# Second buffers for the attention features, and the next tile's one-hots in four pieces between the attention tiles

## The chip, the cores and the metric

One NeuronCore of a Trainium2 chip runs the whole program. The metric is the device time of one execution in microseconds. The kernel is written engine by engine: TensorE (PE), VectorE (DVE), ScalarE (ACT), GpSimd (POOL) and SyncE (SP) each have their own instruction stream, in order, and meet through semaphores.

## The reference, cut to what matters

A graph block over 6250 nodes of width 256 with 100,000 edges, sorted by destination. Three branches: mean aggregation over the edges, linear attention, and a mixture of experts over the sum.

```python
xn = layernorm(x)
# gnn: gather by source, sum by destination, divide by the degree
Wh = xn @ W + b
h = segment_sum(Wh[src], dst) / max(deg, 1)
# mix: linear attention over all nodes, 8 heads of 32
q, k = elu(xn @ wq + bq) + 1, elu(xn @ wk + bk) + 1
kv = einsum('blhd,blhe->bhde', k, v);  k_sum = k.sum(axis=1)
att = (q @ kv) / (q . k_sum + 1e-6) @ wo + bo
x = x + h + att
# ffn: top-1 of 8 experts, capacity 977, hidden 1024
x = x + moe(layernorm(x))
```

## The kernel before

The nodes are 49 tiles of 128. A first part (up to 244 us) normalises x, writes a table of its rows to HBM, and sums keys by values. Then the main loop runs over steps t = 0 to 50, one for each node tile, and the same `step` stands in each engine's stream.

Aggregation. The edges are chunks of 128, four chunks are a group (`G = 4`). GpSimd gathers the source rows of a group by four indirect DMAs (`gather`, line 612) into a ring of seven groups (`RQ = 7`), and goes on once TensorE has released a slot (semaphore `slots`, line 609). VectorE makes one-hots of a chunk's destinations against the node ids of the tile: `early(t + 1)` (line 1489) makes those of the first four groups of the next tile in one operation of 128 x 2048, `one_hot` (line 1463) makes each further group's, 128 x 512, once TensorE is done with its buffer. The four buffers are the tile `onehot`. TensorE opens the sums of the next tile at the end of step t (`sum_start`, two matmuls, lines 999 and 1000), waits for `oh_ready` (`sum_ready`), and adds group by group (`sum_rest`, `add`: four matmuls of line 972 and one of line 975, which counts degrees). Tile 1 has twelve groups, tile 10 six, the last ones three.

Attention. Steps 0 to 9 carry it for all 49 tiles: three pairs of tiles in steps 0 to 4 (`SIX = 5`), two pairs in steps 5 to 8, one pair and the last tile in step 9 (`T0 = 10`). For tile b, TensorE does the query of tile b+1 (`query`, line 1038), the divisor of b (`divisor`, line 1048, reads qf), the mixing and output projection of b-1 (`mixed`, lines 1065 to 1067, reads qn), and the transposes that spread the divisors of b (`spread`, line 1056, reads qn). ScalarE does Relu of the next query (line 735, into qr), the copy of the reciprocal divisors into qn over the heads (line 752), and Exp of the next query (line 735, into qe). VectorE does the divisor and reciprocal (lines 1541 and 1543, `rden`), the residual of b-1 (`keep`, lines 1530 and 1532, reads pY and a row load), the product of qf and the spread divisors (line 1550, writes qn), and the features of the next tile (`queries`, line 1522, writes qf). There is one qn and one qf. So ScalarE waits for the mixing of b-1 before its copy of b:

```python
a.wait_ge(S["rd_ok"], b + 1)
a.sem_inc(S["act_hold"], 1)
if not isinstance(b, int) or b >= 1:
    a.wait_ge(S["at_ps"], b)
    a.sem_inc(S["act_hold"], 1)
```

and VectorE waits for its own product (`qn_ok`) before it writes the next qf.

Order of a step with attention. TensorE: projection of the sums of t-1 and the counts, attention pairs, transposes of the sums of t (`turn_sums`, line 1136), opening and adding of tile t+1. VectorE: late one-hots of t, degrees (line 1566, waits for the last group), placing of t-2, `combine` (line 1584), attention pairs, `next_tile` (the early one-hots of t+1 and the register load of the ends of t+2), output row of t-1, residual, routing. SyncE loads the residual rows of x two tiles ahead (line 379) and one expert's second weights, 1 MB, per step (line 449). From step 10 on there is no attention; a step then does one expert job.

`y` (three rows of 128 x 256) is used by the expert part (`post`) alone, from step 11 on.

## Time and profile before

| | us |
|---|---|
| median of 3 runs | 1596.01 |
| the runs | 1574.16, 1596.01, 1596.28 |
| the profiled execution | 1592.81 |
| its span, first to last instruction | 1591.1 |
| steps 0 to 9 (line 1566 of tile 0 to that of tile 10) | 487.6 |
| steps 10 to 47 | 716.2 |

The profile is of one execution. PEclk is the granted clock of TensorE as a share of 2.4 GHz, mean over a stretch; it has the two levels 1.0 and 0.5. Engine rows give start, duration, line and operation, then tile names as out<-in; in brackets the idle time of the engine before it and what ended that. A row with "x8" merges eight instructions.

### The profile page before, as it was taken

The page shows a single profiled execution, that of the slowest core. Times are in us where ns is not written, and L with a number is a line of the kernel's source. Part 1 is how long each engine was busy: PE and PEld are TensorE (multiplying, and loading weights), DVE is VectorE, ACT ScalarE, POOL GpSimd, SP SyncE. Part 2 cuts the span into 40 slices and gives each one's busy share as a digit, 9 for nine tenths or more (in the row PEclk, how much of TensorE's full clock was granted, in tenths as well). Part 3 has the DMA queues.
Part 4 walks back from the last instruction along what each step waited for, and adds up shares of the span by engine and source line. Part 5 has one row for each costly group of instructions (what it writes and reads, how often), then busy time and mean ns, then how long its engine had stood idle before and what let it go on. Part 6 is the DMA issues. An engine that isn't in the chain of part 4 may idle for free.

```text
span 1591.1 us, 34008 instructions
## 1 busy us (share of the span) xinstructions
PE 1225.0 (77%) x5962; PEld 832.1 (52%) x5963; DVE 853.9 (54%) x3172; ACT 558.4 (35%) x1460; POOL 961.5 (60%) x969
## 2 busy tenths in 40 slices
PE   3689768587887777778768778787878788787796
PEld 2466535253454444434445445465556566566795
DVE  6754322233324434446655556577567677677454
ACT  4732212021222223233333334344444454455342
POOL 4547776556465356556767777777777777761111
PEclk9599985667577768788887898899999999999898
DMA  7683333233343234444554555555455555544362
GB/s 227 181 265 104 103 105 106 74 122 98 93 138 113 62 120 138 122 128 144 160 160 132 161 163 166 159 163 165 159 169 182 170 171 175 164 148 153 118 185 92
DMA packets 141740, 228.99 MB, mean 144 GB/s; under 512 B 29855, under 2 KB 86723, under 8 KB 141618
## 3 DMA queue, kind: packets, MB, share of 16 engines
q0 software_dynamic: 42800, 115.65, 23.6%
q1 hardware_dynamic: 97454, 111.65, 22.8%
q14 instruction: 103, 0.84, 0.2%
q10 hardware_dynamic: 1364, 0.54, 0.1%
q8 instruction: 19, 0.31, 0.1%
HBM read 194.65 MB, written 34.81 MB: 144 GB/s over the span
## 4 chain that ended last, share of the span: by engine, by line
PE 35%; issue 23%; POOL 21%; DVE 8%; DMA 4%; ACT 3%; POOLq 3%; DVEq 2%; SPq 1%; ACTq 0%; PEldq 0%
POOL shared L612 20%; PE pA L972 6%; PE pH L1127 6%; PE pY L1118 5%; PE pQ L1038 4%; PE pY L1067 3%; PE pY L1065 2%; PE pH L1056 2%; PE pH L1048 2%; DVE onehot L1489 1%; DMA shared<-table,idx 1%; ACT shared L752 1%; PE pD L975 1%; PE pX L1095 1%; DMA shared<-in_L_ffn_w_dram 1%
## 5 line engine op out<-in xcount | busy, mean ns | idle before, releaser
L612 POOL DMA_INDIRECT shared<-table,idx x784 | 810.3, 1034 | 414.2 <-issue 248.2
L972 PE MATMUL pA<-shared,onehot 128*128 x976 | 291.1, 427 | 201.8 <-POOLq L589 109.8
L972 PEld LDWEIGHTS pA<-shared,onehot 128*128 x976 | 101.4, 104 | 383.1 <-issue 336.1
L1127 PE MATMUL pH<-shared 128*128 128x128 f32 x1664 | 203.1, 283 | 21.4 <-DMA shared<-in_L_ffn_w_dram 21.4
L1127 PEld LDWEIGHTS pH<-shared 128*128 128x128 f32 x1664 | 201.7, 199 | 26.0 <-DMA shared<-in_L_ffn_w_dram 23.8
L1118 PE MATMUL pY<-w2s,shared 128*128 x832 | 202.2, 398 | 15.8 <-issue 12.8
L1118 PEld LDWEIGHTS pY<-w2s,shared 128*128 128x128 f32 x832 | 161.1, 199 | 41.1 <-issue 20.3
L800 ACT ACTIVATE shared<-pH,b1s 128x128 f32<-128x128 f32 x416 | 118.0, 369 | 106.3 <-PE pH L1127 99.9
L725 ACT ACTIVATE shared<-pA,rdeg 128x256 f32<-128x256 f32 x49 | 23.2, 473 | 365.4 <-DVE rdeg L1578 343.8
L1566 DVE CUSTOM_DVE_ANT_1 pD<-pD,ident 128x512 f32<-128x512 f32 x49 | 34.3, 700 | 169.3 <-PE pD L978 161.8
L549 POOL DMA_INDIRECT out_dram<-shared,jtok x52 | 56.6, 1088 | 111.8 <-issue 111.5
L1489 DVE TENSOR_TENSOR onehot<-node_ids,dst_t 128x2048 f16 (+1 forms) x49 | 112.4, 2294 | 8.7 <-issue 8.1
L975 PE MATMUL pD<-onehot,c 128*128 x244 | 103.1, 423 | 0.0
L735 ACT ACTIVATE shared<-pQ,bqs 128x128 f32<-128x128 f32 x196 | 60.2, 358 | 87.5 <-PE pQ L1038 84.1
L562 POOL DMA_INDIRECT rows<-rows_sb,row_at x49 | 50.1, 1022 | 63.2 <-issue 59.7
L1038 PE MATMUL pQ<-xts,wqs 128*128 (+1 forms) x392 | 76.1, 354 | 6.9 <-ACT shared L735 5.7
L1463 DVE TENSOR_TENSOR onehot<-node_ids,dst_t 128x512 f32 (+1 forms) x65 | 45.1, 694 | 59.0 <-PE pD L975 40.4
L1095 PE MATMUL pX<-wgs,shared 128*128 128x264 f32 x196 | 70.3, 492 | 7.4 <-issue 5.6
L1038 PEld LDWEIGHTS pQ<-xts,wqs 128*128 128x128 f32 x392 | 65.7, 253 | 19.1 <-issue 18.7
L1530 DVE TENSOR_TENSOR xts<-pY,shared 128x256 f32 (+1 forms) x49 | 20.8, 425 | 86.4 <-PE pY L1067 85.2
L1679 DVE SCALAR_TENSOR_TENSOR shared<-pY,shared 128x256 f32<-128x256 f32 x52 | 25.2, 484 | 73.2 <-ACT shared L786 58.7
L765 ACT ACT_TABLE_LOAD x49 | 62.9, 1283 | 0.9
(277 smaller groups left out, 1850.9 us busy)
## 6 DMA issues: line engine op xcount, KB each, us to landing
shared<-in_L_ffn_w_dram SPq DMA_DIRECT2D x104, 512.0 KB
shared<-table,idx POOLq DMA_INDIRECT x784
w2s<-in_L_ffn_w_dram SPq DMA_DIRECT2D x8, 1024.0 KB
rows<-rows_sb SPq DMA_DIRECT2D x7, 1040.0 KB, 14.6
shared<-rows SPq DMA_DIRECT2D x52, 130.0 KB
shared<-in_L_ffn_b_dram SPq DMA_DIRECT2D x52, 128.0 KB
shared<-in_x_dram SPq DMA_DIRECT2D x12, 512.0 KB, 9.0
table<-w2s SPq DMA_DIRECT2D x12, 512.0 KB, 3.4
```

Source lines behind the costliest of these rows:

```text
L549: g.indirect_dma_start(out[:, :], bass.IndirectOffsetOnAxis(ap=jtok[:, b:b + 1], axis=0), fin[:, b, :], None, bounds_check=N - 1, oob_is_e ...
L612: g.indirect_dma_start(gathered[:, s * G + j, :], None, table[:, :], bass.IndirectOffsetOnAxis(ap=idx[:, q * G + j:q * G + j + 1], axis=0) ...
L735: ins = a.activation(out_[:, k * P:(k + 1) * P], pQ[:, k * P:(k + 1) * P], f, bias=bqs[:, k:k + 1])
L765: a.activation(sd[:, 0:1], sc[:, 1:2], ACT.Sqrt, bias=eps[:, 0:1]).then_inc(S["sd_ok"], 1)
L800: ins = a.activation(hs[:, h * FC // 2 + c, :], ph[:, c * P:(c + 1) * P], ACT.Relu, bias=b1s[:, bass.ds(e * FC + h * FC // 2 + c, 1)])
L972: m = pe.matmul(pA[:, :], onehot[:, n % OQ, j, :], groups[:, f % RQ, j, :], start=False, stop=stop)
L975: m = pe.matmul(pD[:, :], ones16, onehot[:, n % OQ, :, :].rearrange("p g n -> p (g n)"), start=False, stop=False)
L1038: ins = pe.matmul(pQ[:, m * P:(m + 1) * P], wqs[:, k, m * P:(m + 1) * P], xts[:, bass.ds(t, 1), k, :].rearrange("p t n -> p (t n)"), start ...
L1095: ins = pe.matmul(pX[:, 0:GW], st[:, m * P:(m + 1) * P], wgs[:, m, :], start=(m == 0), stop=(m == DK - 1))
L1118: ins = pe.matmul(pY[:, 0:D], hs[:, c, :], w2s[:, bass.ds(e * FC * D + c * D, D)], start=(c == 0), stop=(c == FC - 1))
L1127: ins = pe.matmul((pH0, pH1)[h][:, c * P:(c + 1) * P], w1b[:, h, k, c * P:(c + 1) * P], xjt[:, k * P:(k + 1) * P], start=(k == 0), stop=(k ...
L1489: v.tensor_tensor(onehot[:, :, :, :].rearrange("p q g n -> p (q g) n"), nodes_of(t).rearrange("p (a n) -> p a n", a=1).broadcast_to([P, EA ...
```

## The change

`qn` and `qf` get a second buffer each, in the rows 1 and 2 of `y`; the parity of the tile in its pair selects the buffer. ScalarE's wait for `at_ps` and VectorE's wait for `qn_ok` are gone. On VectorE the features of the next tile stand ahead of the product of this one, and its wait for its own `qf_ok` is gone. The early one-hots of tile t+1 are made by four operations of 128 x 512 (`early_part`), one behind each of the first four attention tiles of the step; in step 9 the first behind the first tile and three behind the second. The loop over pairs on VectorE is written out.

```diff
--- before.py
+++ after.py
@@ -300,6 +300,8 @@
             else:
                 eng.wait_ge(S["ln_xv"], i * HALF_B + j - HALF_B + 1)
 
+        qn_of, qf_of = (qn, y[:, 1, :]), (qf, y[:, 2, :])
+
         def attended(t):
 
             return xts[:, bass.ds(t, 1), :, :].rearrange("p t k n -> p (t k n)")
@@ -735,7 +737,7 @@
                     ins = a.activation(out_[:, k * P:(k + 1) * P], pQ[:, k * P:(k + 1) * P], f, bias=bqs[:, k:k + 1])
                 return ins
 
-            def attend(b):
+            def attend(b, par):
 
                 more = not isinstance(b, int) or b + 1 < NT
                 if more:
@@ -745,19 +747,16 @@
                     query_part(qr, ACT.Relu)
                 a.wait_ge(S["rd_ok"], b + 1)
                 a.sem_inc(S["act_hold"], 1)
-                if not isinstance(b, int) or b >= 1:
-                    a.wait_ge(S["at_ps"], b)
-                    a.sem_inc(S["act_hold"], 1)
                 each = rden[:, :].rearrange("p (h a) -> p h a", a=1).broadcast_to([P, HEADS, HD])
-                a.activation(qn.rearrange("p (h d) -> p h d", h=HEADS), each, ACT.Copy).then_inc(S["dn_ok"], 1)
+                a.activation(qn_of[par].rearrange("p (h d) -> p h d", h=HEADS), each, ACT.Copy).then_inc(S["dn_ok"], 1)
                 if more:
                     query_part(qe, ACT.Exp).then_inc(S["qe_ok"], 1)
 
             def attend_pairs(lo, hi):
 
                 with a.Fori(lo, hi) as i:
-                    attend(2 * i)
-                    attend(2 * i + 1)
+                    attend(2 * i, 0)
+                    attend(2 * i + 1, 1)
 
             def deviation(t):
 
@@ -810,13 +809,13 @@
                     count_on(t)
                 if pairs:
                     if isinstance(t, int) and t == 0:
-                        attend(0)
-                        attend(1)
+                        attend(0, 0)
+                        attend(1, 1)
                         attend_pairs(1, pairs[1])
                     else:
                         attend_pairs(*pairs)
                     if isinstance(t, int) and t == T0 - 1:
-                        attend(NT - 1)
+                        attend(NT - 1, 0)
                 if turn:
                     job_rows(t - T0 + 1)
                 if inner or 1 <= t <= NT:
@@ -1040,49 +1039,49 @@
                                             start=(k == 0), stop=(k == DK - 1))
                     return ins
 
-                def divisor(t):
+                def divisor(t, par):
 
                     pe.wait_ge(S["qf_ok"], t + 1)
                     pe.sem_inc(S["pe_hold"], 1)
                     for m in range(DK):
-                        ins = pe.matmul(pH0[:, 0:HEADS], qf[:, m * P:(m + 1) * P], ks[:, m, :], start=(m == 0), stop=(m == DK - 1))
+                        ins = pe.matmul(pH0[:, 0:HEADS], qf_of[par][:, m * P:(m + 1) * P], ks[:, m, :], start=(m == 0), stop=(m == DK - 1))
                     ins.then_inc(S["den_ps"], 1)
 
-                def spread(t):
+                def spread(t, par):
 
                     pe.wait_ge(S["dn_ok"], t + 1)
                     pe.sem_inc(S["pe_hold"], 1)
                     for m in range(DK):
-                        ins = pe.transpose(pH1[:, m * P:(m + 1) * P], qn[:, m * P:(m + 1) * P], ident[:, :])
+                        ins = pe.transpose(pH1[:, m * P:(m + 1) * P], qn_of[par][:, m * P:(m + 1) * P], ident[:, :])
                     ins.then_inc(S["rx_ps"], 1)
 
-                def mixed(t):
+                def mixed(t, par):
 
                     pe.wait_ge(S["qn_ok"], t + 1)
                     pe.sem_inc(S["pe_hold"], 1)
                     pe.wait_ge(S["at_ok"], t + 1)
                     pe.sem_inc(S["pe_hold"], 1)
-                    pe.matmul(pY[:, 0:GW], qn[:, 0:P], ms[:, 0, :], start=True, stop=False)
+                    pe.matmul(pY[:, 0:GW], qn_of[par][:, 0:P], ms[:, 0, :], start=True, stop=False)
                     pe.matmul(pY[:, 0:D], two16[:, :], bo16[:, :], start=False, stop=False)
-                    pe.matmul(pY[:, 0:GW], qn[:, P:D], ms[:, 1, :], start=False, stop=True).then_inc(S["at_ps"], 1)
-
-                def attend(b):
+                    pe.matmul(pY[:, 0:GW], qn_of[par][:, P:D], ms[:, 1, :], start=False, stop=True).then_inc(S["at_ps"], 1)
+
+                def attend(b, par):
 
                     inner = not isinstance(b, int)
                     if inner or b + 1 < NT:
                         pe.wait_ge(S["qe_ok"], b + 1)
                         pe.sem_inc(S["pe_hold"], 1)
                         query(b + 1).then_inc(S["q_ps"], 1)
-                    divisor(b)
+                    divisor(b, par)
                     if inner or b >= 1:
-                        mixed(b - 1)
-                    spread(b)
+                        mixed(b - 1, 1 - par)
+                    spread(b, par)
 
                 def attend_pairs(lo, hi):
 
                     with pe.Fori(lo, hi) as i:
-                        attend(2 * i)
-                        attend(2 * i + 1)
+                        attend(2 * i, 0)
+                        attend(2 * i + 1, 1)
 
                 def project_sum(t):
 
@@ -1157,14 +1156,14 @@
                         ins.then_inc(S["px_ps"], 1)
                     if pairs:
                         if isinstance(t, int) and t == 0:
-                            attend(0)
-                            attend(1)
+                            attend(0, 0)
+                            attend(1, 1)
                             attend_pairs(1, pairs[1])
                         else:
                             attend_pairs(*pairs)
                         if isinstance(t, int) and t == T0 - 1:
-                            attend(NT - 1)
-                            mixed(NT - 1)
+                            attend(NT - 1, 0)
+                            mixed(NT - 1, 0)
                             pe.wait_ge(S["at_ok"], NT + 1)
                     if out_:
                         expert(t - T0 - 1)
@@ -1491,6 +1490,16 @@
                                     dst_t[:, bass.ds(ch % EQ * G, EARLY * G)].rearrange("p (g a) -> p g a", a=1).broadcast_to([P, EARLY * G, P]),
                                     ALU.is_equal).then_inc(S["oh_ready"], 1)
 
+                def early_part(t, q):
+
+                    ch = v.snap(first_r)
+                    ins = v.tensor_tensor(onehot[:, q, :, :],
+                                          nodes_of(t).rearrange("p (a n) -> p a n", a=1).broadcast_to([P, G, P]),
+                                          dst_t[:, bass.ds(ch % EQ * G + q * G, G)].rearrange("p (g a) -> p g a", a=1).broadcast_to([P, G, P]),
+                                          ALU.is_equal)
+                    if q == EARLY - 1:
+                        ins.then_inc(S["oh_ready"], 1)
+
                 def some():
 
                     mid, end = v.snap(mid_r), v.snap(end_r)
@@ -1512,14 +1521,11 @@
                     if not isinstance(t, int) or t + 2 < NT:
                         load_ends(t + 2)
 
-                def queries(t):
-
-                    if not isinstance(t, int) or t > 0:
-                        v.wait_ge(S["qn_ok"], t)
-                        hold(v, "dve_hold")
+                def queries(t, par):
+
                     v.wait_ge(S["qe_ok"], t + 1)
                     hold(v, "dve_hold")
-                    v.scalar_tensor_tensor(qf, qe, 1.0, qr, ALU.min, ALU.add).then_inc(S["qf_ok"], 1)
+                    v.scalar_tensor_tensor(qf_of[par], qe, 1.0, qr, ALU.min, ALU.add).then_inc(S["qf_ok"], 1)
 
                 def keep(t, landed_at, par):
 
@@ -1543,19 +1549,11 @@
                     v.reciprocal(rden[:, :], rden[:, :]).then_inc(S["rd_ok"], 1)
                     if inner or t >= 1:
                         keep(t - 1, i * 16 + 16 if par else i * 16, 1 - par)
-                    v.wait_ge(S["qf_ok"], t + 1)
-                    hold(v, "dve_hold")
+                    if inner or t + 1 < NT:
+                        queries(t + 1, 1 - par)
                     v.wait_ge(S["rx_ps"], t + 1)
                     hold(v, "dve_hold")
-                    v.tensor_tensor(qn, qf, pH1[:, 0:D], ALU.mult).then_inc(S["qn_ok"], 1)
-                    if inner or t + 1 < NT:
-                        queries(t + 1)
-
-                def attend_pairs(lo, hi):
-
-                    with v.Fori(lo, hi) as i:
-                        attend(i, 0)
-                        attend(i, 1)
+                    v.tensor_tensor(qn_of[par], qf_of[par], pH1[:, 0:D], ALU.mult).then_inc(S["qn_ok"], 1)
 
                 def degrees(t, more):
 
@@ -1691,7 +1689,7 @@
                     v.tensor_copy(jtok[:, bass.ds(j % FB, 1)], jrow[:, j % JB, C_TOK:C_TOK + 1])
                     v.tensor_tensor(fin[:, j % FB, :], yc, jrow[:, j % JB, 0:D], ALU.add).then_inc(S["fin_ok"], 1)
 
-                def step(t, planned=True, job=True, pairs=None):
+                def step(t, planned=True, job=True, pairs=None, three=True):
 
                     inner = not isinstance(t, int)
                     if inner or t < NT:
@@ -1701,16 +1699,27 @@
                         if inner or t >= 2:
                             place(t - 2)
                         combine(t)
-                        if not inner and t == 0:
-                            attend(0, 0)
-                            attend(0, 1)
-                            attend_pairs(1, pairs[1])
-                        else:
-                            attend_pairs(*pairs)
-                        if not inner and t == T0 - 1:
+                        lo, hi = pairs
+                        last_pairs = not inner and t == T0 - 1
+                        attend(lo, 0)
+                        early_part(t + 1, 0)
+                        attend(lo, 1)
+                        early_part(t + 1, 1)
+                        if last_pairs:
+                            early_part(t + 1, 2)
+                            early_part(t + 1, 3)
                             attend((NT - 1) // 2, 0)
                             keep(NT - 1, (NT - 1) // 2 * 16 + 16, 0)
-                    if inner or t + 1 < NT:
+                        else:
+                            attend(lo + 1, 0)
+                            early_part(t + 1, 2)
+                            attend(lo + 1, 1)
+                            early_part(t + 1, 3)
+                            if three:
+                                attend(lo + 2, 0)
+                                attend(lo + 2, 1)
+                        load_ends(t + 2)
+                    elif inner or t + 1 < NT:
                         next_tile(t)
                     if not pairs and (inner or t < NT):
                         combine(t)
@@ -1778,16 +1787,16 @@
                 v.sem_inc(S["at_ok"], 1)
 
                 c(v.tensor_scalar(rows_sb[:, RB - 1, C_TOK:C_TOK + 1], chunk_id[:, 0:1], float(-P), None, ALU.add))
-                queries(0)
+                queries(0, 0)
                 some()
                 step(0, False, False, (0, 3))
                 step(1, False, False, (3, 6))
                 with v.Fori(2, SIX) as t:
                     step(t, False, False, (3 * t, 3 * t + 3))
                 with v.Fori(SIX, T0 - LEAD) as t:
-                    step(t, False, False, (2 * t + SIX, 2 * t + (SIX + 2)))
+                    step(t, False, False, (2 * t + SIX, 2 * t + (SIX + 2)), False)
                 with v.Fori(T0 - LEAD, T0 - 1) as t:
-                    step(t, True, False, (2 * t + SIX, 2 * t + (SIX + 2)))
+                    step(t, True, False, (2 * t + SIX, 2 * t + (SIX + 2)), False)
                 step(T0 - 1, True, False, (2 * (T0 - 1) + SIX, (NT - 1) // 2))
                 step(T0, True, False)
                 with v.Fori(T0 + 1, NT - 1) as t:
```

## Rows read from the trace of the kernel before

**Rows 1.** Windows, steps 0 to 9: us, busy (count) by engine, PEclk, DMA share, GB/s.

```profile
244.80:732.40 487.60, 373.03 (x1420) 206.25 (x1419) 187.57 (x627) 116.97 (x326) 271.54 (x285) 0.71 0.37 110
```

**Rows 2.** Waits of GpSimd from 244 to 735 us: sum, times, longest.

```profile
POOL shared L612 <- PE pA L972: 126.3, 11, 19.1
```

**Rows 3.** Windows: attention of steps 0, 1, 5, 6, 8 and 9, and sum of all ten.

```profile
247.19:281.99 34.80, 29.67 (x99) 19.12 (x99) 9.36 (x34) 9.05 (x30) 18.28 (x19) 0.55 0.32 91
323.32:356.69 33.37, 28.22 (x104) 17.68 (x102) 9.86 (x35) 9.71 (x30) 16.88 (x19) 0.64 0.41 125
...
553.93:575.45 21.52, 17.54 (x61) 10.99 (x61) 6.42 (x24) 6.44 (x19) 13.66 (x15) 0.59 0.55 165
596.00:613.04 17.04, 12.93 (x62) 7.70 (x61) 6.42 (x24) 6.43 (x19) 11.45 (x13) 0.88 0.60 185
...
669.24:685.15 15.91, 11.57 (x62) 7.32 (x61) 6.48 (x24) 6.19 (x19) 11.03 (x12) 1.00 0.67 206
701.48:714.54 13.06, 8.74 (x34) 4.90 (x34) 4.70 (x18) 4.26 (x11) 9.27 (x10) 0.75 0.50 147
sum 251.65, PE 204.42 PEld 129.73 DVE 79.23 ACT 76.87 POOL 140.99; mean PE 20.44 PEld 12.97 DVE 7.92 ACT 7.69 POOL 14.10
```

**Rows 4.** Timeline of TensorE in one attention iteration at 1.2 GHz, step 0.

```profile
268.11 2.07 PE L1038 MATMUL pQ<-xts,wqs 128*128 x8
...
272.17 1.25 PE L1067 MATMUL pY<-shared 128*128 128x264 f32 x2
...
274.11 0.66 PE L1056 MATMUL pH<-ident,shared 128*128 128x128 f32 x2 [0.69 <-ACT shared L752]
```

**Rows 5.** Timeline of one attention iteration at 2.4 GHz, step 6.

```profile
602.52 1.15 PE L1038 MATMUL pQ<-xts,wqs 128*128 x8 [0.36 <-ACT shared L735]
...
604.37 0.17 DVE L1541 TENSOR_SCALAR rden<-pH 128x8 f32<-128x8 f32 x1 [0.88 <-PE pH L1048]
...
604.90 0.71 PE L1067 MATMUL pY<-shared 128*128 128x264 f32 x2
...
606.07 0.42 DVE L1530 TENSOR_TENSOR xts<-pY,shared 128x256 f32 x1 [1.30 <-PE pY L1067]
606.07 0.60 ACT L735 ACTIVATE shared<-pQ,bqs 128x128 f32<-128x128 f32 x2
...
606.97 1.15 PE L1038 MATMUL pQ<-xts,wqs 128*128 x8 [0.25 <-ACT shared L735]
```

**Rows 6.** Timeline of the first iteration of step 7.

```profile
632.37 0.20 DVE L1543 RECIPROCAL rden<-rden 128x8 f32<-128x8 f32 x1
632.79 0.41 ACT L752 ACTIVATE shared<-rden 128x256 f32<-128x256 f32 x1 [1.84 <-DVE rden L1543]
...
636.18 0.20 DVE L1543 RECIPROCAL rden<-rden 128x8 f32<-128x8 f32 x1
```

**Rows 7.** Timeline: early one-hots and first group, end of step 6.

```profile
613.10 0.95 POOL L612 DMA_INDIRECT shared<-table,idx  x1 [0.30 <-issue]
...
613.87 2.29 DVE L1489 TENSOR_TENSOR onehot<-node_ids,dst_t 128x2048 f16 x1
614.24 0.64 PE L1000 MATMUL pD<-c 128*128 128x512 f16 x1
614.35 2.63 POOL L612 DMA_INDIRECT shared<-table,idx  x1 [0.30 <-issue]
...
617.45 1.03 PE L972 MATMUL pA<-shared,onehot 128*128 x2 [2.58 <-issue]
```

**Rows 8.** Tile onehot on VectorE, the late one-hots: ns min/median/max.

```profile
L1463 DVE TENSOR_TENSOR onehot<-node_ids,dst_t x65: 679/693/749, 114.5 to 880.1; 128x512 f32 x36, - x29
```

**Rows 9.** Timeline of TensorE: opening and first group, end of step 9.

```profile
720.53 0.63 PE L1000 MATMUL pD<-c 128*128 128x512 f16 x1
721.76 1.03 PE L972 MATMUL pA<-shared,onehot 128*128 x2 [0.60 <-issue]
```

**Rows 10.** Waits of GpSimd in step 6.

```profile
POOL shared L612 <- PE pA L972: 1.9, 1, 1.9
```

## The prediction

> **What bounds the kernel now.** I read the windows first, over the stretch in which attention and aggregation share the steps: steps 0 to 9 take 487.6 of the span's 1591.1 us, TensorE is busy for 373.0 of them at a mean granted clock of 0.71 [rows 1]. The second view is what GpSimd waits for in that stretch: eleven waits, 126.3 us, all for TensorE to release a group of the gather ring (the aggregation matmul of line 972) [rows 2]. So the gathers don't bound steps 0 to 9 as a whole. They bound only the end of a step that needs more than the seven groups in the ring. What GpSimd idles away is the time in which TensorE goes through attention, and a shorter attention moves all that follows forward until that idle time is used up. Third, one window for each step's attention, from its first divisor to its last product: 34.80 us in step 0, 33.37 in step 1 (steps 2 to 4 are like it), 21.52, 17.04, 15.91 and 13.06 in steps 5, 6, 8 and 9 (step 7 is like 6, with a clock of 0.80) [rows 3]; the ten sum to 251.65 us for 49 tiles. Their clock says more than their length. A clock of 0.55 means that 0.9 of the stretch ran at 1.2 GHz, since there are only the two levels 1.2 and 2.4. Worked out so, 31 us of step 0, about 93 of steps 1 to 4, 18 of step 5 and 18 of the rest, together 160 us, ran at 1.2 GHz and 92 at 2.4.
>
> Last, the timeline of one iteration at each level. At 1.2 GHz the query matmuls start at 268.11 and the transposes that end the iteration are done at 274.11 + 0.66 = 274.77, when the next query starts: 6.66 us. The mixing matmuls end at 272.17 + 1.25 = 273.42, the transposes of the divisors start at 274.11 [rows 4]. The 0.69 us between them is ScalarE's copy of the divisors, which waits for the mixing before it because both use the one qn. TensorE does the rest back to back. At 2.4 GHz the period is 606.97 - 602.52 = 4.45 us, and the same copy stands between [rows 5]; there the exponential behind it (ends 606.67) also holds the next query for 0.30. The first iteration of a step is different: rden is late behind the step's head on VectorE, and the copy follows the reciprocal (ends 632.57, copy at 632.79), not the mixing. From its reciprocal to the next it takes 636.18 - 632.37 = 3.81 us at 2.4 GHz [rows 6], and the second buffer doesn't shorten it.
>
> **The second buffers, at the clock of now.** They remove ScalarE's wait for the mixing, VectorE's for its own product before the next query features, and nothing is added but that the features now come before the product. The copy then needs only the divisor, whose matmuls stand ahead of the mixing. Even at 2.4 GHz the reciprocal (0.4 behind 604.37) is done before the last part of the mixing starts at 604.90; at 1.2 GHz that part alone lasts 1.25 us, against 0.22 + 0.41 for handoff and copy. So the transposes start when the mixing ends: 6.66 - 0.69 = 5.97 us, bound by TensorE. At 2.4 GHz TensorE alone would need 604.90 + 0.71 - 602.52 = 3.09 to the end of the mixing and 0.4 for the transposes: 3.5. But ScalarE is late next: divisor at +1.85, reciprocal done at +2.25, copy 0.22 later and 0.41 long, exponential 0.60, query 0.30 behind it: 3.78 [rows 5, 6]. So 3.8 without a one-hot piece beside it.
>
> Next the pieces. The one one-hot operation of 2.29 us [rows 7] becomes four of 128x512; the nearest row is the late one-hot, 0.69 us [rows 8]. I take 0.69, the row of the same size (bounds: 0.57, a quarter of 2.29, and 2.29 if a piece kept the whole's cost). The four sum to 2.77, 0.5 more than now, beside TensorE's work. Queued behind a piece is the next tile's divisor. At 1.2 GHz VectorE has the room: it is busy for 9.36 us in the 34.80 of six tiles [rows 3], 1.6 a tile, and gets 0.69 more in 5.97. At 2.4 GHz the order is: keep at +3.55 for 0.5, features 0.43, product 0.42, piece 0.69, with about 0.1 between: VectorE is free at about +5.95, while the next divisor is there at 3.78 + 1.85 = 5.63. The 0.3 us spreads over two iterations, since the divisor releases the exponential for the query after next: 3.9 with a piece, 3.8 without, 3.85 in the mean, a saving of 0.6. With a piece at 2.29 it would be 0.8 more, 4.7, and the saving would be gone at this level and kept at the other.
>
> The counts: 160 / 6.66 = 24 iterations at 1.2 GHz; of the other 25, ten are first iterations and gain nothing. 24 x 0.69 + 15 x 0.6 = 25.6 us. Step 9 has three pieces in a row ahead of its third tile, two more than elsewhere: 2 x 0.69 and the handoffs, 1.6 us back. Net 24 us.
>
> **The gap at the start of the aggregation.** Now TensorE opens the sums at 614.24 and adds its first group at 617.45, 3.21 us later, 1.3 behind the end of the one-hots (613.87 + 2.29 = 616.16) [rows 7]. In step 9, where the one-hots are done in time, the same path takes 721.76 - 720.53 = 1.23 us [rows 9]: that is the sequencer's own. The pieces are done by then in every step: in steps of two pairs the last starts behind the last product, while TensorE still has two transposes, two opening matmuls and the 1.2 us ahead of it. So 2.0 us go in nine steps: 18 us (bounds 0 and 2.0 each: 0 where GpSimd's groups would be the last to come, but at that point the ring is full).
>
> Nothing else moves: no DMA is added or dropped, and the loads of the residual rows are released by the same additions, only sooner. The register load of the ends of the tile after next stands behind the pieces, as it did behind the whole. What could be late next is GpSimd. Its idle time in step 6 is only 1.9 us [rows 10], though 126.3 over all. That step follows one in which a full ring was handed over, and needs six of the seven groups, so I price it at 0 with a bound of 9 us.
>
> A rule bears on this place. While the whole one-hot ran (2.29 us) a gather took 2.63 us, against 0.95 for the one ahead of it [rows 7]: GpSimd is held while VectorE runs it. The Trainium skill, "SBUF — State Buffer", section "Who interferes with whom", says that the pair of ports which the two engines share is locked for a whole instruction and the other engine stands still; by that rule, the trace agrees, and the pieces would hold the gathers for 2.8 us in each step, now while the ring is being filled and not at its end. That would be 28 us over ten steps if GpSimd set the time. It doesn't, by rows 2, so that the sum stays as it is and only the bound of 9 us rests on it.
>
> **The sum, and the clock.** With the clock as now: 24 + 18 = 42 us. The profiled execution is at 1592.8 us (span 1591.1, 1.7 around it), so 1551. That execution is 3 us below the median shown (1596.0), and the fastest of the three runs is at 1574, which is a spread as large as half the gain.
>
> But the clock need not stay. In steps 1 to 4 attention begins at 2.4 GHz and falls within it; the whole stretch of step 8 keeps it at 1.00, that of step 6 0.88 [rows 3]. At 2.4 GHz TensorE's own work is 3.5 of each 4.45 us, so it idled for about 1 us in each iteration before the clock fell. The change takes 0.6 of it away. I expect that steps 1 to 4, which hold 93 / 6.66 = 14 of the slow iterations, keep 2.4 GHz through most of attention: 14 x (5.97 - 3.85) = 30 us more. Step 0 (its first tile has no mixing to fill the time) and step 5 (18 of its 21.5 us are at 1.2 GHz, so it fell already in its first iteration, which doesn't change) stay as they are. So 1551 - 30 = 1521 us. GpSimd's idle time bears that: 30 / 4 + 7 is some 14 us in such a step, against waits that average 126.3 / 11 = 11.5 and are longest, 19.1, in these early steps.
>
> **Rivals.** (B) Only the waits go and the clock falls where it does now: 1551. For it: the clock fell in nine of ten stretches, even with TensorE busy 28.22 of 33.37 us. (D) The clock stays at 2.4 GHz in all of attention: 24 x 2.12 = 51 us over B, 1500. Here too is a rule: the Trainium skill, "TensorE: Matmul & The Clock Gate", section "Loop structure matters more than you think", has matmuls stay at the high clock when they follow one another without long waits; by that the attention would be at 1.00 today, and rows 3 speak against it. (C) The other side: the clock falls earlier, so that the 25 iterations at 2.4 GHz go at 5.97 too. Its place is the start of each step's attention. Its price: ten first iterations from 3.8 and fifteen from 4.45 to 5.97, 22 + 23 = 45 us; against it 24 x 0.69 + 18 - 1.6 = 33 us of gains. That gives 1593 + 12 = 1605 us, slower than before; it decides from 18 of the 25 on. Against it: the change leaves less idle time than before at every place, and I know of no row in which less idle lowered the clock. (E) GpSimd becomes the bound in steps 5 to 9, with the pieces holding its gathers: 9 us on top of the forecast, 1530.
>
> **Chances.** Forecast (1521) 0.45, B 0.29, D 0.12, E 0.08, C 0.06. The range 1492 to 1562 reaches over D (1500) and B (1551) with the bounds of the gap and the piece; outside are C and the ends of B and D, under 2 in 10. A measurement of this kernel tells about 2% from no change. Faster by that means under 1564 us: the forecast, D, E and most of B, 0.86. Within 2%: C and the rest of B, 0.12. Slower, over 1628, needs C and more: 0.02.
>
> **What would show it.** Right: iteration periods near 6.0 us at 1.2 GHz and 3.8 to 3.9 at 2.4; no wait of ScalarE's divisor copy on the mixing; 1.2 us from the opening matmul to the first group in steps 0 to 8; the ten attention stretches at some 200 us in place of 251.65, steps 1 to 4 at a clock over 0.9; GpSimd's wait for the ring down from 126 to 126 - 72 = 54 us; steps 10 and later unchanged in length. Wrong: periods at 2.4 GHz over 4.2 (VectorE's order binds), pieces over 0.8 us each, a wait of the addition of line 1530 on a row load, or GpSimd without any wait for the ring from step 1 on.

## The result and the profile after

The changed kernel runs in 1479.73 us (median of 10 runs, 1477.02 to 1487.33). The kernel before, run beside it, has 1588.22 us (10 runs, 1574.16 to 1596.28). The ratio is 0.9327, 95% interval 0.9292 to 0.9362: faster by 6.7%. The prediction was 1521 us in a range of 1492 to 1562. Direction and terms were there, the size was not; the time lies below the range, and below the rival in which the clock stays up (1500).

The profiled execution after took 1484.16 us, with a span of 1482.4. Steps 0 to 9, one window (columns as in [rows 1]):

```profile
249.66:625.40 375.74, 292.62 (x1420) 168.52 (x1420) 182.31 (x656) 117.02 (x326) 269.91 (x284) 0.91 0.48 142
```

375.7 us in place of 487.6: 111.9 less, all of the gain and 3 us more. (The part ahead of step 0 was 4.8 us longer in this execution, the part behind step 9 1.7 shorter; the change touches neither.) TensorE does the same 1420 matmuls in 80 us less busy time, at a clock of 0.91 in place of 0.71. The windows of attention, in the order of [rows 3]:

```profile
252.02:274.36 22.34, 19.46 (x99) 14.18 (x99) 11.18 (x39) 9.33 (x30) 17.06 (x17) 0.85 0.44 124
312.92:332.89 19.97, 17.67 (x104) 11.95 (x102) 11.59 (x40) 10.05 (x30) 14.80 (x16) 1.00 0.64 182
...
478.76:492.18 13.42, 10.60 (x63) 7.16 (x61) 8.00 (x29) 6.87 (x19) 9.08 (x10) 1.00 0.69 217
510.17:523.38 13.21, 10.55 (x63) 7.13 (x61) 7.96 (x29) 6.87 (x19) 10.24 (x12) 1.00 0.71 219
...
598.04:607.97 9.93, 6.78 (x34) 4.03 (x34) 6.74 (x22) 4.25 (x11) 7.78 (x8) 0.89 0.54 156
sum 166.72, PE 138.51 PEld 94.70 DVE 96.38 ACT 81.21 POOL 121.99; mean PE 13.85 PEld 9.47 DVE 9.64 ACT 8.12 POOL 12.20
```

Attention sums to 166.7 us against 251.65, and eight of the ten stretches are at 1.00. In step 0 the clock falls in the first iterations as before, but comes back within the stretch (0.85 in place of 0.55); in step 9 it falls later than before (0.89 in place of 0.75). Splitting every step at the same four events gives, summed over steps 0 to 9:

| part of the step | before | after | difference |
|---|---|---|---|
| line 1566 to first divisor | 36.0 | 35.4 | -0.6 |
| first divisor to last product | 251.6 | 166.7 | -84.9 |
| last product to opening of the sums | 16.7 | 9.9 | -6.7 |
| opening to first group | 29.9 | 12.1 | -17.7 |
| first group to the next line 1566 | 153.4 | 151.5 | -1.9 |

The gap at the start of the sums came as forecast (nine steps x 2.0 = 18); it is 1.0 to 1.1 us in steps 0 to 4 and 1.4 to 1.7 in steps 5 to 8. This is it in step 4, TensorE's and VectorE's timeline, to be held against [rows 7]: 462.69 - 461.55 = 1.14 us, with no one-hot operation in sight.

```profile
461.55 0.38 PE L999 MATMUL pD<-c 128*128 128x512 f16 x1
...
462.69 1.03 PE L971 MATMUL pA<-shared,onehot 128*128 x4 [0.76 <-issue]
```

One iteration in step 4, from the timeline, the partner of [rows 5]:

```profile
442.57 1.16 PE L1037 MATMUL pQ<-xts,wqs 128*128 x8 [0.25 <-ACT shared L737]
...
443.10 0.69 DVE L1496 TENSOR_TENSOR onehot<-node_ids,dst_t 128x512 f16 x1
...
444.22 0.17 DVE L1547 TENSOR_SCALAR rden<-pH 128x8 f32<-128x8 f32 x1 [0.44 <-PE pH L1047]
444.43 0.20 DVE L1549 RECIPROCAL rden<-rden 128x8 f32<-128x8 f32 x1
...
444.76 0.41 ACT L751 ACTIVATE shared<-rden 128x256 f32<-128x256 f32 x1 [0.37 <-DVE rden L1549]
444.76 0.71 PE L1066 MATMUL pY<-shared 128*128 128x264 f32 x2
445.08 0.61 ACT L737 ACTIVATE shared<-pQ,bqs 128x128 f32<-128x128 f32 x2
...
446.09 1.15 PE L1037 MATMUL pQ<-xts,wqs 128*128 x8 [0.36 <-ACT shared L737]
...
447.75 0.17 DVE L1547 TENSOR_SCALAR rden<-pH 128x8 f32<-128x8 f32 x1
```

The copy waits for the reciprocal alone and runs beside the mixing. The period is 446.09 - 442.57 = 3.52 us; where the loop does not turn it is 3.41. The piece (0.69) is done 0.44 us before the divisor arrives. Read from divisor to divisor, the periods behind the first of steps 1 to 8 are 3.41 to 3.85 us, 3.51 in the mean. GpSimd's waits for the ring and VectorE's for a residual row, in steps 0 to 9 (against [rows 2]):

```profile
POOL shared L614 <- PE pA L971: 15.5, 9, 7.0
```

```profile
DVE xts L1536 <- DMA shared<-in_x_dram: 5.6, 4, 1.5
```

126.3 us of waiting are down to 15.5. And the addition of line 1536 now waits four times for its row of x, 5.6 us: the shorter period has met the loads.

### The profile page after: what moved, and what is told of

It is laid out like the page before. It is cut to its first block, busy times and chain, and to the rows that moved or that the text cites. A ratio compares the mean times of both kernels' runs of the same rounds, so it can differ in the third digit from the quotient of the medians.

```text
span 1482.4 us, 33822 instructions
## 1 busy us (share of the span) xinstructions
PE 1148.0 (77%) x5962; PEld 796.1 (54%) x5963; DVE 858.9 (58%) x3202; ACT 557.6 (38%) x1460; POOL 963.5 (65%) x969
## 4 chain that ended last, share of the span: by engine, by line
PE 29%; POOL 27%; issue 26%; DMA 6%; DVE 4%; POOLq 4%; ACT 2%; SPq 1%; DVEq 1%; ACTq 0%; PEldq 0%
POOL shared L614 25%; PE pH L1126 6%; PE pY L1117 5%; PE pA L971 5%; DMA shared<-table,idx 3%; PE pQ L1037 2%; PE pX L1094 1%; PE pY L1066 1%; PE pY L1064 1%; DMA shared<-in_x_dram 1%; DMA shared<-in_L_ffn_b_dram 1%; PE pD L974 1%; DMA shared<-in_L_ffn_w_dram 1%; PE pH L948 1%; PE pH L1047 1%
## 5 line engine op out<-in xcount | busy, mean ns | idle before, releaser
L971 PE MATMUL pA<-shared,onehot 128*128 x976 | 279.9, 414 | 194.9 <-POOLq L591 112.0
L971 PEld LDWEIGHTS pA<-shared,onehot 128*128 x976 | 98.4, 101 | 367.6 <-issue 320.3
L1488 DVE TENSOR_TENSOR onehot<-node_ids,dst_t 128x2048 f16 (+1 forms) x39 | 89.5, 2294 | 9.1 <-issue 9.1
L1037 PE MATMUL pQ<-xts,wqs 128*128 (+1 forms) x392 | 59.5, 298 | 10.9 <-ACT shared L737 10.7
L1037 PEld LDWEIGHTS pQ<-xts,wqs 128*128 128x128 f32 x392 | 51.1, 203 | 20.1 <-issue 19.8
```

What stands on the lines that cost most here:

```text
L971: m = pe.matmul(pA[:, :], onehot[:, n % OQ, j, :], groups[:, f % RQ, j, :], start=False, stop=stop)
L1037: ins = pe.matmul(pQ[:, m * P:(m + 1) * P], wqs[:, k, m * P:(m + 1) * P], xts[:, bass.ds(t, 1), k, :].rearrange("p t n -> p (t n)"), start ...
L1488: v.tensor_tensor(onehot[:, :, :, :].rearrange("p q g n -> p (q g) n"), nodes_of(t).rearrange("p (a n) -> p a n", a=1).broadcast_to([P, EA ...
```

## The experiments

Each run is a variant of the changed kernel or, where it says so, of the kernel before, timed in three rounds beside the kernel before (its medians were 1582 to 1589 us). "Attention" is the sum of the ten windows, from the profiled execution of each.

**Buffers alone.** The four pieces go, the whole operation is back behind the attention.

```diff
-                        early_part(t + 1, 0)
...
-                        load_ends(t + 2)
-                    elif inner or t + 1 < NT:
+                    if inner or t + 1 < NT:
                         next_tile(t)
```

> The second buffers and the new order on VectorE, with the whole one-hot operation back behind the attention. Theory 1 (the clock of attention stays at 2.4 GHz because TensorE idles less inside an iteration): attention sums to about 167 us at a clock near 1.0 as in the changed kernel, and only the nine gaps before the first group return, 18 us: about 1500 us, a ratio to before of 0.945. Theory 2 (the clock stays because the 3.2 us gap between attention and the sums is gone): with the gap back the clock falls inside attention as before, at least 20 iterations at 6.0 us in place of 3.5: about 1550 us, 0.975.

1493.33 us, ratio 0.9418 (0.9341 to 0.9495). Attention 166.3 us with a clock of 1.00 in nine stretches; the opening gap is back at 28.8 us. Theory 1: the clock of attention needs neither the pieces nor that the gap is gone. The 18 us of the gap cost 15 in steps 0 to 9 (390.8 against 375.7). The pieces cost attention nothing that shows: 166.7 with them, 166.3 without.

**Pieces alone.** One qn and one qf, and with them the old waits (ScalarE's copy for the mixing, VectorE's features for its own product) and the old order; the diff shows the buffers.

```diff
-        qn_of, qf_of = (qn, y[:, 1, :]), (qf, y[:, 2, :])
+        qn_of, qf_of = (qn, qn), (qf, qf)
```

> One buffer each, the old waits and the old order, with the one-hots in four pieces. Theory 1: only the gap goes, 9 x 2.0 = 18 us, and attention stays near 250 us at a clock of about 0.65: 1570 us, 0.988. Theory 2: the clock stays at 2.4 GHz through attention, some 24 iterations at 4.5 in place of 6.7 us: about 1520 us, 0.96. If a piece is late for the divisor with one buffer, up to 0.3 us in each of 38 iterations come on top of either.

1557.97 us, 0.985 (0.9766 to 0.9934). Attention 235.5 us. That lies between the theories. The gap is gone (10.9 us), and in steps 1 and 3 the clock held, in 2 and 4 it fell:

```profile
321.25:347.05 25.80, 19.56 (x104) 12.32 (x102) 12.30 (x39) 9.46 (x30) 17.35 (x19) 1.00 0.54 164
375.49:408.59 33.10, 27.96 (x103) 17.64 (x102) 12.23 (x40) 9.54 (x29) 17.86 (x18) 0.63 0.44 131
```

So at a period of 4.5 us the clock can go either way, and steps with the same work take 26 or 33 us.

**One wait put back.** ScalarE's copy waits for the mixing again; buffers, order and pieces stay.

```diff
                 a.wait_ge(S["rd_ok"], b + 1)
+                if not isinstance(b, int) or b >= 1:
+                    a.wait_ge(S["at_ps"], b)
```

> The changed kernel with one wait put back: ScalarE's copy of the divisors waits for the mixing of the tile before. The period at 2.4 GHz is then 4.3 to 4.5 us, TensorE idle for 1 us of it. Theory 1: the clock falls inside attention as before, about 20 slow iterations of 6.6 us: 1480 + 20 x 3.1 + 29 x 0.9, less what GpSimd hides, about 1550 us, 0.975. Theory 2: the clock stays, 49 x 0.9 = 44 us more at most: about 1515 us, 0.955.

1544.29 us, 0.9753 (0.9665 to 0.9842): some 65 us (1544.29 - 1479.73) of the gain of 108 are lost with this one wait, near theory 1's number (1550). Attention 230.2 us; the clock fell in seven of the stretches, and where it held, most periods were 4.25 to 4.4 us. Steps 2 and 3:

```profile
377.04:401.77 24.73, 18.56 (x104) 11.94 (x102) 12.17 (x41) 9.68 (x30) 17.29 (x18) 1.00 0.57 176
424.40:457.99 33.59, 28.37 (x101) 18.52 (x99) 12.19 (x41) 9.59 (x29) 19.54 (x20) 0.59 0.45 134
```

**The old order on VectorE.** Product first, features of the next tile behind it, both buffers kept.

```diff
-                    if inner or t + 1 < NT:
-                        queries(t + 1, 1 - par)
                     v.wait_ge(S["rx_ps"], t + 1)
                     hold(v, "dve_hold")
                     v.tensor_tensor(qn_of[par], qf_of[par], pH1[:, 0:D], ALU.mult).then_inc(S["qn_ok"], 1)
+                    if inner or t + 1 < NT:
+                        queries(t + 1, 1 - par)
```

> The changed kernel with the features of the next tile behind the product again, both buffers kept. If the order on VectorE is what took 3.85 (predicted) down to 3.45 us (measured), the divisor matmuls wait for the features again and each iteration is 0.2 to 0.4 us longer, 10 to 20 us in attention: 1485 to 1500 us, 0.935 to 0.945. If the order doesn't matter (the prediction's sum gave it nothing), the time is that of the changed kernel, 1480 us, 0.932.

1487.49 us, 0.9375 (0.9296 to 0.9453). The time doesn't tell it from the changed kernel; the trace does. Behind the first iteration of steps 3 to 7 the periods are 3.72 to 3.80 us, attention is 173.9 us (the clock was also down for a while in step 8). The first periods of these steps (3.40) and those of step 1 (3.55) hardly move. Where the order counts, it is worth 0.2 to 0.25 us an iteration, which the prediction had left out.

**Filler matmuls in the kernel before.** No wait, buffer or order is touched; TensorE gets two zero matmuls where it would stand still.

```diff
                         mixed(b - 1)
+                    for c in range(2):
+                        pe.matmul(pH1[:, 0:D], zero16, any16[:, 0:D], start=True, stop=True)
                     spread(b)
```

> The kernel before with two zero matmuls of 256 columns (f16) behind each mixing, in the time in which TensorE waits for ScalarE's copy (0.69 us); they write the bank that the transposes overwrite. No wait, buffer or order changes. Theory 1 (idle time of TensorE inside the iteration makes the clock fall): the clock of attention rises from about 0.65 to over 0.85, and with slow iterations of 6.65 us turned into 4.5 the time falls by 20 to 50 us: about 1550 us, 0.975. Rival (the clock follows something else, and the gain came from the waits alone): attention stays at about 250 us and its clock at 0.65: 1588 us or a few more, 1.00.

1559.07 us, 0.9822 (0.9751 to 0.9893): faster than the kernel before, for added work. In the profiled execution (1539.9 us) attention fell from 251.65 to 200.4 us. Its windows of steps 0 and 1, and the sum:

```profile
249.96:274.69 24.73, 19.58 (x109) 12.91 (x109) 9.35 (x34) 9.05 (x30) 17.56 (x19) 1.00 0.43 127
316.18:341.93 25.75, 21.04 (x116) 13.49 (x114) 9.86 (x35) 9.45 (x30) 16.64 (x19) 1.00 0.54 162
...
sum 200.44, PE 158.10 PEld 102.28 DVE 79.23 ACT 75.36 POOL 135.02; mean PE 15.81 PEld 10.23 DVE 7.92 ACT 7.54 POOL 13.50
```

Nine stretches are at 1.00, and the transposes still wait for the copy (0.47 us idle, behind the filler):

```profile
330.97 0.38 PE L1080 MATMUL pH<-c 128*128 128x256 f16 x2
331.82 0.41 PE L1056 MATMUL pH<-ident,shared 128*128 128x128 f32 x2 [0.47 <-ACT shared L752]
```

So the clock alone is worth 51 us of attention in this profile, which is that of the fastest execution. The other four took 1555 to 1562 us at a mean clock of 0.885 to 0.888, against 0.908: TensorE was at 1.2 GHz for longer in them, and no profile says where. In the medians the filler is worth 23 us (1581.77 - 1559.07), 1.8%.

**Filler with the pieces.** The pieces-only kernel with the same two matmuls.

```diff
                         mixed(b - 1, 1 - par)
+                    for c in range(2):
+                        pe.matmul(pH1[:, 0:D], zero16, any16[:, 0:D], start=True, stop=True)
                     spread(b, par)
```

> One buffer each and the old waits, the one-hots in four pieces, and the two zero matmuls of 256 columns behind each mixing. If clock, gap and waits are three separate terms, this has the first two without the third: attention at a clock near 1.0 with periods of 4.56 us, 200 us in sum, the gap of 1.1 us: 1588 - 50 - 18 = 1520 us, 0.957. If the pieces and the filler give the same gain twice (both only raise the clock), 1540 us or more, 0.97.

1537.06 us, 0.9757 (0.9653 to 0.9861), between the two numbers. The clock held in steps 1 to 4 and 6 to 8, but stayed down in step 0 (35.3 us at 0.53) and step 5 (21.6 us at 0.58), so that attention is 217.3 us. The expectation had it at 200. Filler makes the high clock likely, not certain.

**Less work.** The matmul of the output bias goes, in both kernels: bo, the bias of the attention output, is left out of the result.

```diff
-                    pe.matmul(pY[:, 0:D], two16[:, :], bo16[:, :], start=False, stop=False)
```

> The changed kernel without the matmul that adds the output bias of the mixing (bo is left out of the result): about 0.3 us less TensorE work in each of 49 iterations. If GpSimd's gathers bound steps 0 to 9 of the changed kernel (its waits for the ring are down to 15.5 us), at most a few us are gained: 1475 to 1480 us. If TensorE and ScalarE bound them still, 49 x 0.3 = 15 us go: about 1465 us.

> The control for the run above: the kernel before without the matmul that adds the output bias (bo is left out). Here GpSimd waits 126 us for the ring in steps 0 to 9, so all that attention loses is gained: 24 iterations at 1.2 GHz x 0.4 to 0.6 and 25 at 2.4 GHz x 0.3, about 18 us, unless the clock falls earlier by the work that is missing: 1570 us, 0.989; with the clock lower, 1588 us or more.

After: 1480.76 us, 0.9321 (0.9254 to 0.9389), the time of the changed kernel. Most of its periods are still 3.39 to 3.53 us, so TensorE's queue does not set them at 2.4 GHz. In steps 2 and 5 the clock fell, as it did not with the matmul in place. In step 2 the fall comes behind a late row of x, for which the addition waited 2.85 us:

```profile
371.19 0.42 DVE L1535 TENSOR_TENSOR xts<-pY,shared 128x256 f32 x1 [2.85 <-DMA shared<-in_x_dram]
```

The transposes of the iteration before take 0.41 us, those of this one 0.66. The lighter work is therefore not shown to be the cause there; in step 5 no such wait stands. This run doesn't tell whether GpSimd is the bound, since attention did not get shorter (168.7 us). Before: 1549.29 us, 0.9756 (0.9667 to 0.9846), 33 us faster where 18 were expected. Attention 215.0 us. In steps 0, 1 and 3 the clock fell and came back within the stretch, from periods of 5.9 to 6.0 us in place of 6.66; in steps 5 to 8 it fell as well, and stayed down at 6.0 to 6.2 (0.57 and 0.58). In steps 2 and 4 it held at 1.00, at a period of 4.15 us in which TensorE still idles for 1.0 to 1.1, as much as at the old 4.56.

**Filler in the changed kernel.** The same two matmuls as in the filler runs above, with both buffers in place.

> The changed kernel with the same two zero matmuls. Its attention is at 2.4 GHz but for step 0, so the filler has little left to give; at that clock it lies on TensorE for 0.2 us an iteration. If the loop through VectorE and ScalarE sets the period (3.41 to 3.55 us), nothing changes but step 0, which keeps its clock: 1475 to 1480 us, 0.93. If TensorE sets it, 49 x 0.2 = 10 us more: 1490 us.

1481.46 us, 0.9392 (0.9317 to 0.9467): no gain in time. Attention 165.9 us. The expectation had step 0 keep its clock; it fell there for a while all the same (20.9 us at 0.92).

**The next loops.** First ScalarE's exponential ahead of its copy, then also the features ahead of the residual addition on VectorE.

```diff
                 if more:
+                    query_part(qe, ACT.Exp).then_inc(S["qe_ok"], 1) 
                 a.wait_ge(S["rd_ok"], b + 1)
...
-                if more:
-                    query_part(qe, ACT.Exp).then_inc(S["qe_ok"], 1)
```

```diff
                     v.reciprocal(rden[:, :], rden[:, :]).then_inc(S["rd_ok"], 1)
-                    if inner or t >= 1:
-                        keep(t - 1, i * 16 + 16 if par else i * 16, 1 - par)
                     if inner or t + 1 < NT:
                         queries(t + 1, 1 - par)
+                    if inner or t >= 1:
+                        keep(t - 1, i * 16 + 16 if par else i * 16, 1 - par)
```

> The changed kernel with ScalarE's exponential of the next query ahead of its copy of the divisors. If the loop query, divisor, reciprocal, copy, exponential, query sets the period, the exponential leaves it and TensorE's own 3.3 us is next: 0.15 to 0.2 us of each of 49 iterations, 7 to 10 us of attention. What of it reaches the time tells whether GpSimd bounds the steps now: all of it gives 1472 us; with GpSimd as the bound 1478 us or more. Bad case: the copy comes 0.3 us later than now and the transposes wait for it: no gain.

> The kernel with the exponential first, and on VectorE the features of the next query ahead of the residual addition. In the run before, the trace shows what took the place of ScalarE's loop: mixing, addition, features, divisor, mixing (3.4 to 3.55 us). This order breaks that loop too, and TensorE's own work is left: periods of about 3.2 us, attention some 10 us shorter than 166. If GpSimd bounds steps 0 to 9 now (its waits for the ring are at 9 us), the sum of the adding stretches grows by as much and the time stays at 1478 to 1483 us; if it doesn't, 1470 us.

The first: 1483.01 us, 0.9396 (0.9316 to 0.9477), no gain. In steps 2 to 8 the first period of a step went from 3.40 to 3.12 or 3.17, the others mostly stayed at 3.4 to 3.6. The second: 1478.09 us, 0.9309 (0.9238 to 0.938), not told from the changed kernel. But the trace shows a change: attention 156.7 us, 10 less, with every stretch at 1.00 (3.7 of the 10 are in step 0, whose clock did not fall this time); the adding stretches 154.6, 3.1 more; steps 0 to 9 369.7, 6.0 less. GpSimd's waits for the ring are at 5.8 us, and the addition waits seven times for a row of x:

```profile
POOL shared L614 <- PE pA L971: 5.8, 7, 2.0
```

```profile
DVE xts L1536 <- DMA shared<-in_x_dram: 7.0, 7, 1.5
```

Of 10 us taken off attention a third comes back in the adding stretches: in steps 0 to 9 TensorE's waits for gathers go from 18.3 us in the changed kernel to 20.7, those for late one-hots from 7.2 to 10.1. That looks like a new bound setting in, but it is not shown: the adding stretches of the other runs lie between 150.4 and 153.4 us, and each run has one profile.

## Why the prediction was wrong

**The clock, the largest miss.** The prediction had steps 1 to 4 keep 2.4 GHz, and steps 0 and 5 "stay as they are". The second half of this step failed; it left ten of the 24 slow iterations at 1.2 GHz. Step 5 did not fall at all (13.42 us at 1.00), steps 6 and 7 lost what slow time they had, step 0 fell but rose again inside attention, and step 9 lost part. That is nearly the prediction's rival D, 21 us below the forecast, that it gave 0.12. The reasoning was right in kind: the filler run shows that work put into the idle time keeps the clock up in most stretches, with no wait or order touched, and the one restored wait shows the reverse. What it got wrong is how much depends on it. It took the fall as a matter of each step's place; it is near a balance at the old period (26 or 33 us for like steps in the pieces-only run), and TensorE's idle time of 1.0 to 1.1 us in each iteration, cut to 0.25 to 0.4 in most, moves nearly all steps to one side.

The prediction named a rule of the Trainium skill for rival D ("TensorE: Matmul & The Clock Gate", section "Loop structure matters more than you think") and held [rows 3] against it. The rule's direction was right for the changed kernel: 1.00 in eight stretches. For the kernel before the rows still differ from it, since TensorE's longest idle time in the iterations of [rows 4] and [rows 5] was 0.69 us, and the clock of step 1 was at 0.64.

**The period at 2.4 GHz.** Forecast 3.8 to 3.9, measured 3.51 in the mean. Terms of the sum were too large. The divisor arrives at +1.65 us (444.22 - 442.57), not +1.85: in the iteration of [rows 5] its matmuls had waited for the features, and these now come before the product.

```profile
603.06 0.42 DVE L1522 SCALAR_TENSOR_TENSOR shared<-shared 128x256 f32<-128x256 f32 x1 [0.33 <-DVE shared L1550]
...
603.63 0.58 PE L1048 MATMUL pH<-ks,shared 128*128 128x8 f32 x4
```

The old-order run, with 3.73, puts this effect at 0.2 to 0.25. The copy follows the reciprocal by 0.13 to 0.15, not 0.22, and the exponential starts 0.32 behind the copy's start, not at its end (0.41). And the pieces delay nothing, where 0.3 us had been set. The period before was also read too short: 4.45 us is one distance between two queries, while from divisor to divisor it is 4.56 in steps 6 and 8. The late divisor is also what was missed in "ten are first iterations and gain nothing": in steps 3 to 8 they went from 3.8 to 3.40. Together (39 periods lie between divisors, ten of them first ones) 29 x 0.34 + 10 x 0.4 = 14 us. D's 1500 less 14 is 1486, and the profiled execution took 1484. That they agree so closely is in part luck: D had no slow time in steps 0 and 9, where the trace still has some, and it took the old period at 2.4 GHz 0.1 us short.

**The period at 1.2 GHz.** The term 24 x 0.69 was too small in size. It took only the idle time before the transposes off 6.66 us and gave 5.97. In step 0 of the changed kernel, at a clock of 0.53, one divisor follows the other in 5.3 us, and so it does in steps 0 and 8 of the old-order run (5.37 and 5.38, at 0.50 and 0.51):

```profile
255.00 0.86 PE L1047 MATMUL pH<-ks,shared 128*128 128x8 f32 x4
...
257.19 1.25 PE L1066 MATMUL pY<-shared 128*128 128x264 f32 x2
258.23 0.64 PE L1055 MATMUL pH<-ident,shared 128*128 128x128 f32 x2
258.65 1.92 PE L1037 MATMUL pQ<-xts,wqs 128*128 x8
260.36 0.79 PE L1047 MATMUL pH<-ks,shared 128*128 128x8 f32 x4
```

The transposes start 1.04 us after the last part of the mixing, not after its 1.25, and the query 0.42 after them in place of 0.66. So wait and order together were worth about 1.3 us at this level, twice what was set; few iterations were left there to gain it.

**What was right.** The opening gap, 17.7 us against 18. The cost of a piece, 0.69 us against a median of 0.686. That ScalarE's wait for the mixing was the wait that mattered: restored, it takes back 65 us. The stretch from the last product to the opening shrank by 6.7 us, and with ScalarE's wait restored it is 15.4 again, so that most of it belongs to the same wait. GpSimd's idle time did bear the gain in steps 0 to 9, though it is nearly used up: 15.5 us against the 54 expected for 72 us of gain; for the measured 112 the same subtraction gives 14. The marker "a wait of the addition on a row load" appeared, 5.6 us, too little to weigh.

**The gathers and the pieces.** The bound of 9 us for pieces that hold GpSimd was not needed. The 267 gathers of steps 0 to 9 took 974 ns in the mean, the 268 before 978, the 268 of the buffers-only run 998. In step 6 a piece beside a gather makes it 1.21 us at the most:

```profile
512.44 0.69 DVE L1496 TENSOR_TENSOR onehot<-node_ids,dst_t 128x512 f16 x1
512.73 1.21 POOL L614 DMA_INDIRECT shared<-table,idx  x1 [0.30 <-issue]
514.25 0.95 POOL L614 DMA_INDIRECT shared<-table,idx  x1 [0.31 <-issue]
515.57 0.96 POOL L614 DMA_INDIRECT shared<-table,idx  x1 [0.16 <-issue]
516.31 0.69 DVE L1496 TENSOR_TENSOR onehot<-node_ids,dst_t 128x512 f16 x1
516.84 0.98 POOL L614 DMA_INDIRECT shared<-table,idx  x1 [0.30 <-issue]
```

The Trainium skill's "SBUF — State Buffer", section "Who interferes with whom", calls the shared pair of ports an exclusive lock. The first gather above agrees in direction: it starts inside a piece with 0.40 us to go (it ends at 513.13), and lasts 0.26 us longer. The worst beside a piece starts 0.06 us behind its start (step 1, 318.97) and takes 1.44 us, 0.49 more than one alone. But a gather that starts ahead of the piece or at its end mostly loses nothing, so four short operations cost GpSimd less than their length.

**Left open.** Why the clock fell where it did. The runs show that less idle time, or filler, keeps it up and that a period of 4.5 us is near the balance; they do not show what decides a single step. TensorE's idle time alone does not. With the output bias left out of the kernel before, steps 2 and 4 held 2.4 GHz with the 1.0 to 1.1 us of it in an iteration at which the kernel before fell. With it left out of the changed kernel, step 5 fell within its first iteration, while steps 3, 4 and 6 to 8 held with the same 1.33 us of idle time in theirs. Nor was it tried to give GpSimd less work, so how much time stands behind it is not measured.

## What to carry to other kernels

Read the granted clock of each stretch before pricing a wait. A wait of 0.7 us inside a loop cost 0.85 us an iteration directly (4.25 to 4.4 against 3.41 to 3.56) and over 2 us more in each iteration that fell to 1.2 GHz; the small wait was worth 65 us over 49 iterations. When an engine is the last to arrive, follow the loop through every engine with the new order in place, not with offsets read from the old one: an operation that had waited carries that wait in its offset. And a cheap test tells the two effects apart: fill the idle time with work that nobody needs, and see whether the time falls.

## What the runs showed of the hardware

- Added work made the kernel faster. Two zero matmuls of 256 columns in each of 49 iterations took the clock of attention, 0.55 to 0.88 in nine of ten stretches, to 1.00 in nine of ten in the profiled execution, and 1.8% off the median.
- At 1.2 GHz the clock rose again within attention when the iteration lasted some 5.3 us (changed kernel, step 0); at 6.0 us (less work in the kernel before) it rose in three stretches and stayed down through nearly all of four, and it mostly stayed down at 6.66.
- With less work to do in each iteration the changed kernel lost its clock in two steps where the full one did not (steps 2 and 5: 23.7 and 15.0 us, at 0.86 and 0.77, in place of 20.7 and 13.4). In step 2 a late row of x had stopped TensorE first; in step 5 the cause is open. The other stretches, at the same clock, are shorter by 0.6 us at most.
- A gather on GpSimd that starts inside a 0.69 us one-hot operation of VectorE takes up to 1.46 us in place of 0.95 (changed kernel, 345.36); one already under way mostly keeps its 0.95.
